# A nine-layer graph attention network on one core: VectorE's row peaks and reciprocals ahead of a slot's maxima, spreads and projections three slots behind, maxima spread anew

## What was changed

On VectorE, `columns` is called at the turn's own slot and not one later, and with the reciprocals it stands ahead of the slot's maxima. On GpSimd, the sum for the early groups' shift stands behind the last split. In the tables, the turns are moved by up to two slots, a spread comes three slots behind its columns (it was two), the projection of chunks 0 to 2 three slots behind the turn of the nodes (it was two), the last two reciprocals come one slot earlier, and the maxima are spread over other slots; their number and sizes stay.

```diff
@@ -1723,18 +1723,13 @@
                         at = 2 * PARTED * l + PARTED + c
                         pool.wait_ge(shift_step, at)
                         nc.gpsimd.tensor_tensor(early_rest[:, c, :, :], rest, early_rest[:, c, :, :], ALU.subtract).then_inc(shift_step, 1)
-                        pool.wait_ge(shift_step, at + 1)
-                        if l:
-
-                            pool.wait_ge(fall_ready, PARTED * (l - 1) + c + 1)
-                        nc.gpsimd.tensor_tensor(early_shift[:, c, :], early_rest[:, c, 0, :], early_rest[:, c, 1, :], ALU.add).then_inc(shift_ready, 1)
                     if G:
 
                         pool.wait_ge(dst_turned, G)
                     nc.gpsimd.tensor_tensor(cols(0), rest, nothing[:, :, :], ALU.add).then_inc(dst_step, 1)
                     pool.wait_ge(dst_step, 4 * G + 1)
-                    if c < PARTED and first == 0:
-                        pool.wait_ge(shift_step, 2 * PARTED * l + c + 1)
+                    if c < PARTED:
+                        pool.wait_ge(shift_step, 2 * PARTED * l + (PARTED if first else 0) + c + 1)
                     nc.gpsimd.tensor_tensor(rest, rest, cols(0), ALU.subtract).then_inc(dst_step, 1)
                     pool.wait_ge(dst_step, 4 * G + 2)
                     nc.gpsimd.tensor_tensor(cols(1), rest, nothing[:, :, :], ALU.add).then_inc(dst_step, 1)
@@ -1742,6 +1737,13 @@
                     nc.gpsimd.tensor_tensor(rest, rest, cols(1), ALU.subtract).then_inc(dst_step, 1)
                     pool.wait_ge(dst_step, 4 * G + 4)
                     nc.gpsimd.tensor_tensor(cols(2), rest, nothing[:, :, :], ALU.add).then_inc(dst_cols_ready, 1)
+                    if c < PARTED and first:
+
+                        pool.wait_ge(shift_step, at + 1)
+                        if l:
+
+                            pool.wait_ge(fall_ready, PARTED * (l - 1) + c + 1)
+                        nc.gpsimd.tensor_tensor(early_shift[:, c, :], early_rest[:, c, 0, :], early_rest[:, c, 1, :], ALU.add).then_inc(shift_ready, 1)
 
                 split_columns(0, 0)
                 split_columns(0, 1)
@@ -1852,18 +1854,18 @@
                     if n % 2 == 0:
                         for k in PAIRS[n // 2]:
                             mask(k)
+                    for k, g, (turn, turn_back, spread_at) in turned_at(n):
+                        if n == turn:
+                            columns(k, g)
+                    for k, c, at, when in finished_at(n, RECIPROCALS):
+                        if at == when:
+                            reciprocals(k, c)
                     for m, (at, t, a, b) in enumerate(maxima_of(l)):
                         if at == slot:
                             take_max(l, m)
                     for m, (at, t, a, b) in enumerate(MAXIMA if l + 1 < LAYERS else ()):
                         if at + SLOTS == slot:
                             take_max(l + 1, m)
-                    for k, g, (turn, turn_back, spread_at) in turned_at(n):
-                        if n == turn + 1:
-                            columns(k, g)
-                    for k, c, at, when in finished_at(n, RECIPROCALS):
-                        if at == when:
-                            reciprocals(k, c)
                     if l == LAYERS - 1 and slot in ADD_X:
                         add_x(ADD_X.index(slot))
                 reciprocals(LAYERS - 1, CHUNKS - 1)
@@ -2267,15 +2269,15 @@
 GROUP_ENDS = {SLOTS * l + slot for l in range(LAYERS) for slot in range(SLOTS)
               if PLACES[slot][2] == GROUPS[PLACES[slot][0]][2] - 1}
 
-ROW_TURNS = ((113, 118, 120), (122, 127, 129), (145, 150, 152), (153, 159, 161), (163, 169, 171), (187, 192, 194), (206, 211, 213))
+ROW_TURNS = ((114, 118, 121), (122, 127, 130), (144, 149, 152), (154, 159, 162), (164, 169, 172), (188, 193, 196), (208, 213, 216))
 FIRST_TURNS = ((), (5, 9, 11)) + tuple(tuple(at - SLOTS for at in row) for row in ROW_TURNS[2:])
-FINISH_PE = ((53, 55, 55, 55, 56, 56, 60), (72, 74, 74, 74, 75, 75, 79), (90, 92, 92, 92, 93, 93, 97),
+FINISH_PE = ((53, 56, 56, 56, 57, 57, 62), (73, 76, 76, 76, 77, 77, 82), (92, 95, 95, 95, 96, 96, 101),
              (107, 109, 109, 109, 110, 110, 131), (133, 135, 135, 135, 136, 136, 141))
-FINISH_ACT = ((52, 55, 55, 56, 59), (71, 74, 74, 75, 78), (89, 92, 92, 93, 96), (106, 109, 109, 110, 130), (132, 135, 135, 136, 140))
-DECODER_PE = tuple((p, p + 3, p + 5, p + 7) for p in (53, 72, 90, 107))
-DECODER_ACT = tuple((p - 1, p + 1, p + 3, p + 5) for p in (53, 72, 90, 107))
-ADD_X = tuple(p + 9 for p in (53, 72, 90, 107))
-RECIPROCALS = (48, 56, 80, 105, 130)
+FINISH_ACT = ((52, 57, 57, 58, 61), (72, 77, 77, 78, 81), (91, 96, 96, 97, 100), (106, 110, 110, 111, 130), (132, 135, 135, 136, 140))
+DECODER_PE = tuple((p, p + 3, p + 5, p + 7) for p in (53, 73, 92, 107))
+DECODER_ACT = tuple((p - 1, p + 1, p + 3, p + 5) for p in (53, 73, 92, 107))
+ADD_X = tuple(p + 9 for p in (53, 73, 92, 107))
+RECIPROCALS = (48, 56, 80, 104, 129)
 
 
 def place(n):
@@ -2305,12 +2307,12 @@
 
 
 ONE, TWO, THREE, ALL = WIDE, 2 * WIDE, 3 * WIDE, NODES
-MAXIMA = (spaced(across(0, 0, TWO) + across(0, TWO, ALL)[0:3], 59 - SLOTS, 76 - SLOTS)
-          + spaced(across(1, 0, TWO) + across(0, TWO, ALL)[3:5] + across(1, TWO, ALL)[0:2], 76 - SLOTS, 94 - SLOTS)
-          + spaced(across(2, 0, TWO) + across(1, TWO, ALL)[2:5] + across(2, TWO, ALL)[0:2], 94 - SLOTS, 117 - SLOTS)
-          + spaced(across(3, 0, ONE), 117 - SLOTS, 122 - SLOTS) + spaced(across(3, TWO, THREE), 122 - SLOTS, 4)
-          + spaced(across(3, ONE, TWO), 4, 10) + spaced(across(2, TWO, ALL)[2:3], 10, 12)
-          + spaced(across(4, 0, ONE), 12, 17) + spaced(across(4, ONE, TWO), 17, 23)
+MAXIMA = (spaced(across(0, 0, TWO) + across(0, TWO, ALL), 59 - SLOTS, 79 - SLOTS)
+          + spaced(across(1, 0, TWO) + across(1, TWO, ALL)[0:4], 79 - SLOTS, 98 - SLOTS)
+          + spaced(across(2, 0, TWO) + across(1, TWO, ALL)[4:5] + across(2, TWO, ALL)[0:3], 98 - SLOTS, 117 - SLOTS)
+          + spaced(across(3, 0, ONE), 117 - SLOTS, 122 - SLOTS) + spaced(across(3, TWO, THREE), 122 - SLOTS, 5)
+          + spaced(across(3, ONE, TWO), 5, 11)
+          + spaced(across(4, 0, ONE), 11, 16) + spaced(across(4, ONE, TWO), 16, 23)
           + spaced(across(2, TWO, ALL)[3:5] + across(4, TWO, THREE), 23, 36)
           + spaced(across(3, THREE, ALL) + across(4, THREE, ALL), 36, 59))
 MAXIMA_FIRST = ([(-2, *piece) for p in range(3) for piece in across(p, 0, ONE)]
```

## The program it belongs to

```python
def _gat_conv(x, src, dst, W, a_src, a_dst, b, n):
    h = x @ W
    al_s = h @ a_src
    al_d = h @ a_dst
    e = jax.nn.leaky_relu(al_s[src] + al_d[dst], NEG_SLOPE)
    m = jax.ops.segment_max(e, dst, num_segments=n)
    ex = jnp.exp(e - m[dst])
    denom = jax.ops.segment_sum(ex, dst, num_segments=n)
    alpha = ex / (denom[dst] + EPS)
    out = jax.ops.segment_sum(alpha[:, None] * h[src], dst, num_segments=n)
    return out + b
...
h = jax.nn.relu(x @ enc_W[0] + enc_b[0])
...
for i in range(9):
    h = jax.nn.relu(_gat_conv(h, src, dst, conv_W[i], conv_att_src[i], conv_att_dst[i], conv_b[i], n))
...
```

## The kernel as it stood

| what | value |
|---|---|
| median of three runs | 2317.95 us (2317.0 to 2319.27) |
| the profiled execution's own time | 2318.05 us |
| its span | 2316.0 us, mean granted TensorE clock 0.934 |
| TensorE, VectorE, ScalarE, GpSimd busy | 2036.3 us (88%), 1930.9 us (83%), 1894.1 us (82%), 364.7 us (16%) |
| the 234 us from 1000 us on (middle layers) | TensorE 216.74, VectorE 202.11, ScalarE 200.98 us, granted clock 0.99 |
| the chain that ended last | TensorE 33%, issue 23%, VectorE 15%, ScalarE 13%, GpSimd 6% |

### One profiled run, no edit

One profiled execution on the slowest core, in us unless ns is written; L12 is line 12 of the kernel. 1 busy time (PEld: TensorE's weight loads), 2 busy tenths in 40 slices (PEclk: granted clock), 3 DMA queues, 4 the chain that ended last, 5 costly groups with the idle time before them and its releaser, 6 DMA issues.

```text
span 2316.0 us, 41156 instructions
## 1 busy us (share of the span) xinstructions
PE 2036.3 (88%) x16242; PEld 1845.8 (80%) x16242; DVE 1930.9 (83%) x2385; ACT 1894.1 (82%) x2581; POOL 364.7 (16%) x711
## 2 busy tenths in 40 slices
PE   5675588989999999989999998998999989999997
PEld 3665477888888888878888888888888878888885
DVE  7798899988898989888898898798889888898442
ACT  2898466988898888878889888898888878888884
POOL 2000012111111211121112112111121121112000
PEclk8655698999999999999999999999999999999997
DMA  4000000000000000000000000000000000000000
GB/s 107 1 1 2 1 1 1 1 1 2 1 1 2 1 2 1 2 1 2 1 2 1 1 1 2 1 1 1 3 1 1 3 1 1 1 10 1 12 24 18
DMA packets 20513, 12.81 MB, mean 6 GB/s; under 512 B 4123, under 2 KB 19698, under 8 KB 20314
## 3 DMA queue, kind: packets, MB, share of 16 engines
q1 hardware_dynamic: 14308, 7.84, 1.3%
q10 hardware_dynamic: 5782, 1.87, 0.5%
q0 software_dynamic: 224, 0.40, 0.1%
HBM read 6.90 MB, written 3.20 MB: 4 GB/s over the span
## 4 chain that ended last, share of the span: by engine, by line
PE 33%; issue 23%; DVE 15%; ACT 13%; POOL 6%; DVEq 0%; POOLq 0%; ACTq 0%
PE psum L1978 21%; DVE ring L1823 7%; DVE largest L1799 6%; ACT psum L2135 6%; PE psum L1959 5%; ACT ring L2142 4%; PE psum L1929 2%; DVE peak L1807 2%; PE psum L1894 2%; POOL node_major L1707 1%; ACT dst_rows L2109 1%; PE psum L1879 1%; POOL dst_cols L1744 1%; POOL held_sums L1700 1%; PE psum L1946 1%
## 5 line engine op out<-in xcount | busy, mean ns | idle before, releaser
L1978 PE MATMUL psum<-hidden,ring 125*125 125x129 f32 x11250 | 1510.1, 281 | 32.7 <-ACT held_sums L2159 22.3
L1978 PEld LDWEIGHTS psum<-hidden,ring 125*125 125x125 f32 x11250 | 1354.9, 191 | 109.6 <-issue 45.3
L1823 DVE SCALAR_TENSOR_TENSOR ring<-psum,counts 125x625 f32<-125x625 f32 x1125 | 867.8, 804 | 301.8 <-PE psum L1959 296.7
L2135 ACT ACTIVATE psum<-drop_row,al_drop 125x625 f32<-125x625 f32 x1125 | 851.3, 784 | 247.7 <-DVE ring L1823 244.5
L1799 DVE SCALAR_TENSOR_TENSOR largest<-counts,al_tiny,largest 125x625 f32<-125x625 int8 (+2 forms) x640 | 848.3, 1327 | 4.9
L2142 ACT ACTIVATE ring<-ring 125x1250 f32<-125x1250 f32 x563 | 694.8, 1234 | 0.9 <-DVE ring L1823 0.8
L1959 PE MATMUL psum<-dst_rows,src_rows 125*125 125x512 bf16 x2250 | 497.8, 303 | 37.9 <-ACT psum L2135 35.8
L1959 PEld LDWEIGHTS psum<-dst_rows,src_rows 125*125 125x125 bf16 x2250 | 272.0, 138 | 60.1 <-ACT psum L2135 45.1
L429 PE MATMUL psum<-code_hot,lane_hot 128*125 128x100 bf16 x784 | 102.7, 312 | 43.0 <-DVE code_hot L373 43.0
L1707 POOL TENSOR_TENSOR node_major<-held_sums,denom 125x640 f32<-125x640 f32 x45 | 75.8, 1684 | 407.2 <-DVE denom L1836 407.2
L429 PEld LDWEIGHTS psum<-code_hot,lane_hot 128*125 128x125 bf16 x784 | 95.3, 212 | 50.4 <-DVE code_hot L373 50.4
(11 more groups left out here) (162 smaller groups left out, 1124.3 us busy)
## 6 DMA issues: line engine op xcount, KB each, us to landing
hidden<-in_x ACTq DMA_DIRECT2D x5, 280.0 KB
windows_d<-packed SPq DMA_DIRECT2D x1, 1400.0 KB
hidden<-in_x SPq DMA_DIRECT2D x5, 280.0 KB
out<-hidden SPq DMA_DIRECT2D x5, 280.0 KB
weights<-in_L_gnn_conv_W SPq DMA_DIRECT2D x1, 576.0 KB, 6.6
att<-in_L_gnn_conv_att_src SPq DMA_DIRECT2D x1, 576.0 KB, 7.0
att<-in_L_gnn_conv_att_dst SPq DMA_DIRECT2D x1, 576.0 KB, 6.9
layer_weights<-in_L_gnn_conv_W SPq DMA_DIRECT2D x8, 64.0 KB, 1.8
```

What stands on the lines that cost most here:

```text
L1823: nc.vector.scalar_tensor_tensor(out=ring[0:LANES, n % RING, :], in0=bent(n), scalar=0.0, in1=counts[:, t, chunk_columns(c)], op0=ALU.min, ...
L1978: last = nc.tensor.matmul(sums(i), ring[0:LANES, n % RING, LANES * i:LANES * (i + 1)], hidden[0:LANES, l % 2, t, :], start=first and i % 3 ...
L2135: nc.scalar.activation(bent(n), drop_row[:, G % ROWS_KEPT, :], ACT.Relu, bias=al_drop[:, l % 2, t, 0:1]).then_inc(bent_ready, 1)
```

## Timing with the edit

New time over old: 0.9897, so faster.

The changed kernel takes 2294.41 us (median of four runs, 2292.03 to 2295.0), the kernel before, measured beside it, 2317.47 us. The ratio is 0.9897, with a 95% interval of 0.988 to 0.9915: 23.1 us less, where 16 were forecast. The profiled execution itself took 2292.03 us, its span is 2290.3 us.

A forecast was written before the change was run, and what follows sets the result against it. TensorE was taken as the fullest engine, idle mostly for unready side steps: 26 us and 21 us saved make 47 us of idle time, a third of it, 16 us, becoming time, giving 2302 us, range 2280 to 2324 us.

The forecast's parts named there:

- the split columns: TensorE's wait in the layers for columns that GpSimd splits, 19.8 us; two thirds of it was to go.
- The divided nodes: TensorE's wait in the layers for nodes that GpSimd divides, 19.7 us; two thirds of it was to go.
- the maximum leaves the chain: On VectorE, a 2.17 us maximum directly ahead of the reciprocals, followed by TensorE's 2.64 us wait, was to leave the chain.
- The third slot: Spread and projection come a slot later; four fifths of their two waits, 21 us of TensorE's idle time, were to go.
- the copied rows: The spread's wait on TensorE for ScalarE's copy, 18.7 us; four fifths of it was to go.
- the features: The projection's wait on TensorE for the features, 7.3 us; four fifths of it was to go.
- The share that becomes time: Of 47 us of TensorE's idle time saved, a third, 16 us, was to become time; the rest is waited for elsewhere.
- the loop's own wait: TensorE's largest wait, 28.2 us for ScalarE's bent rows, counted to the slots' loop and not to the side chains.
- The way to the other side: VectorE stalls at early reciprocals before ScalarE's sums: 1.5 us in each of nine layers, about 2331 us; slower, chance 0.18.

## Looking back

### Why the prediction was right, and which step of it failed

**The time and its main cause.** The forecast was 2302 us, 16 us less than before, and 2294.41 us was measured, 23.1 us less. The main cause is VectorE's order. With the reciprocals and the peaks put ahead of the maxima, the peaks one slot earlier as well, and nothing else changed, the kernel took 2296.49 us against 2317.12 us, 20.6 us less; everything but the order gave 4.3 us. For the columns the mechanism was the one foretold: a maximum (2.17 us at the place read) no longer stands in front of the step for which the side chain waits, and TensorE's wait for the split columns fell from 19.8 us to nothing between 300 and 2170 us with the order alone. How much of that is the order and how much the peaks' earlier slot, no run shows.

**The divided nodes** were to lose two thirds of their wait to the order. With the order alone it went only from 19.7 to 16.2 us. The step that failed is that the maximum leaves the chain: the division now runs beside it, and GpSimd's median division took 2.43 us and not 1.26. The tables were needed: without the new order they left 5.1 us of this wait, with it 4.1 us. The new places of the maxima alone left 13.5 us; the moved turns and the earlier last reciprocals were not taken singly.

**The third slot, the step that failed most.** The prediction let the spread and the projection gain from the third slot: four fifths of TensorE's waits for the copied rows and the features, 21 us of idle time. Those waits did vanish (26.0 us to 1.2), but the third slot costs time. Put back to two slots in the changed kernel, it left 2258.03 us, 36.4 us less than with three. What was overlooked is that all side steps use one area of PSUM, and that ScalarE must copy it out before the next. A later spread can push ScalarE's copy behind the next pair's exponential, and it stands nearer to the next turn in any case. The slots between a spread and the next side step tell it:

| | gaps of one slot | two | three | wait for the area, 300 to 2170 us |
|---|---|---|---|---|
| before | 1 | 4 | 1 | 12.6 us |
| changed | 3 | 3 | 0 | 54.0 us |
| two slots again | 0 | 3 | 3 | 1.8 us |

The table counts the six spreads of a layer with a near follower. The waits hold those behind the copy of the source rows as well, whose gap to the next turn of maxima is two slots before, one in the changed kernel and three with two slots again. With the spreads alone put back, 25.5 of the 36.4 us came back, and the turns' waits for the drop row (33.4 us) were gone. The other 10.9 us lie in the projections and the source columns together; with the source columns' turn alone one slot earlier the kernel took 2287.87 us, which the measurement doesn't tell from no change.

By the Trainium skill, "PSUM — Partial Sum Buffer", section "PSUM bank collisions raise a hardware error", accesses of two engines to one bank and quadrant must be kept apart by semaphores even where their columns differ, so that such a wait can't simply be dropped. No run here left one out. The same page of the Trainium skill says in "Engine vs sequencer instructions" that ScalarE's queue is strictly first in, first out. The trace agrees: the spread began at 1306.11 us, and its copy began at 1310.06 us, at the end of the exponential ahead of it in the list.

**The share that becomes time.** A third of the saved waits was to become time, since the slots' loop would wait elsewhere. Of the four waits that the prediction counted (split columns, divided nodes, copied rows, features) 65.5 - 5.3 = 60.2 us vanished, and 23.1 us became time, 38%. The share was near, the reason only in part: the loop's own wait, TensorE's for the rows that ScalarE bends, grew by 6.9 us, from 28.2 to 35.1 us, while the new waits at the shared area grew by 41.4 us. That the number came out is luck, misses that cancelled: the side waits vanished almost wholly, not by two thirds or four fifths, and the shared area took most of that back. Of the 25.7 us between the two profiled spans, besides, only 15.2 are less idle time of TensorE, a quarter of the 60.2; the other 10.5 are shorter busy time.

**The clock** was no term of the sum, and the prediction gave no reason for that. TensorE's busy time fell by 10.5 us at the same work, and the clock that was not granted between 300 and 2170 us fell from 30.8 to 23.8 us. Part of the gain may therefore belong to stalls that no longer lower the clock; no run separates it. The clock alone doesn't order the times, though: with everything but the new order 13.6 us were not granted and the kernel was 4.3 us faster than before, with the order alone 22.2 us and it was 20.6 us faster.

**The way to the other side** was that VectorE stands still at the reciprocals before ScalarE holds the sums. It exists and is small: over the whole kernel that wait rose from 5.1 us (once) to 9.4 us (5 times). Only the last two of the five reciprocals come a slot earlier, not all, as the prediction reads. Two waits of VectorE that it didn't name grew more: the peaks', now called at the turn's own slot, for TensorE's turn, from 1.5 to 9.6 us, and the maxima's for ScalarE's scaled row, from nothing to 8.6 us. The maxima's new places alone did make the kernel before slower, 2323.63 us against 2317.12 us, and so were no help by themselves.

**What stays open.** With two slots again the kernel differs from VectorE's order alone only in the moved turns, the new maxima, the earlier reciprocals and GpSimd's moved sum, and is 38.5 us faster than it. Wider gaps and the shorter wait for the divided nodes (16.2 to 4.1 us) point the same way, but no run took these parts singly.

### What to carry to other kernels

Where a side chain is threaded into a loop through several engines in program order, put the short step that others wait for ahead of the long one for which nobody waits; here that, with the peaks one slot earlier, gave 20.6 us of 2317. Look then at what the freed step runs beside: here GpSimd's division fell beside a maximum and took twice as long. Before you move a step later to spare its own wait, look at who uses its buffer next: waits of at most 1.3 us were bought off with waits of up to 1.9 us, and 36.4 us lost. And judge each part of a combined change by itself, as the sum had hidden a part that cost more than the whole gained.

### What the runs showed of the hardware

After TensorE had been busy for only 1.36 of 4 us, the granted clock was 0.60 in the next 4 us and the same five transposes took 1.27 us instead of 0.72. A stall of 2.64 us in a side chain thus costs more than its length. By the Trainium skill, "TensorE: Matmul & The Clock Gate", section "What's actually happening", the clock has only two levels, 1.2 GHz when idle and 2.4 GHz when busy; the trace agrees, with 0.50 granted from 1138 to 1141 us and 1.00 from 1142 to 1146 us, and the durations come near to it (1.27 to 0.72 us is a ratio of 1.8).

GpSimd's division of 125 x 640 values takes 1.25 to 1.26 us when no maximum of VectorE runs beside it (24 of 42 in the kernel before). When a maximum began 0.09 to 0.17 us earlier, the division took 1.78 us beside a maximum of 0.83 us, 2.43 us beside one of 1.48 and, in the kernel with the order alone, 3.08 us beside one of 2.13: its own time and nearly all of the maximum's. When the division began 0.12 us earlier, as 8 times in the changed kernel, it kept its 1.25 us, and the maximum of 1.48 us took 2.45. So the two hardly ran at the same time, and the one that began second paid.
